# Pair products of 40 fields: all loads of x on one queue without a wait, and the first group projected side by side

### Which function is being tuned?

```python
xw = jnp.einsum('bfd,de->bfe', inputs, w)
p = xw[:, PAIR_I, :] * inputs[:, PAIR_J, :]     # PAIR_I, PAIR_J = np.triu_indices(40, k=1)
y = p.reshape(B, -1)
```

### What does the change do?

All four loads of x are issued by SyncE one behind the other, with no wait between: fields 0 to 7 of the first tile, its other fields, the second tile (10,240 bytes for each partition), then the last two tiles (20,480 bytes for each partition; before, the last three came as one load of 30,720). ScalarE's queue carries w alone. The first group of fields is projected by sides: the two even fields, which need the lower copy of w, as soon as that has landed, then the two odd ones; ScalarE copies each side by itself, and VectorE's first two fields wait for one side each. Every later tile follows one order (turn the next group, project this one), where before the order of the first tile was used for all. TensorE waits for the second tile and for the last two by themselves.

```diff
--- before.py
+++ after.py
@@ -72,9 +72,12 @@
         w_landed = [sem("w_landed0"), sem("w_landed1")]
         x_first_early_landed = sem("x_first_early_landed")
         x_first_late_landed = sem("x_first_late_landed")
+        x_second_landed = sem("x_second_landed")
         x_rest_landed = sem("x_rest_landed")
         turned = sem("turned")
         turned_copied = sem("turned_copied")
+        side_projected = sem("side_projected")
+        side_ready = sem("side_ready")
         projected = sem("projected")
         xw_ready = sem("xw_ready")
         chunk_ready = sem("chunk_ready")
@@ -85,10 +88,10 @@
         @block.sync
         def _(sp):
             sp.dma_start(x_sb[:, 0:early], x_rows[:, 0:early]).then_inc(x_first_early_landed, DMA_DONE)
-
-            for landed in w_landed:
-                sp.wait_ge(landed, DMA_DONE)
-            sp.dma_start(x_sb[:, row:tiles * row], x_rows[:, row:tiles * row]).then_inc(x_rest_landed, DMA_DONE)
+            sp.dma_start(x_sb[:, early:row], x_rows[:, early:row]).then_inc(x_first_late_landed, DMA_DONE)
+
+            sp.dma_start(x_sb[:, row:2 * row], x_rows[:, row:2 * row]).then_inc(x_second_landed, DMA_DONE)
+            sp.dma_start(x_sb[:, 2 * row:tiles * row], x_rows[:, 2 * row:tiles * row]).then_inc(x_rest_landed, DMA_DONE)
 
             for c, pairs in enumerate(chunk_pairs):
                 slot = c % SLOTS
@@ -114,6 +117,17 @@
                     last = nc.tensor.transpose(xT_ps[g % 2][:, k, :], x_sb[:, t * row + at:t * row + at + P], ident[:, :])
                 last.then_inc(turned, 1)
 
+            def project_first():
+
+                pe.wait_ge(turned_copied, 1)
+                for side, landed in enumerate(w_landed):
+                    pe.wait_ge(landed, DMA_DONE)
+                    d_rows = slice(side * dim, (side + 1) * dim)
+                    for pair in range(GROUP // PAIR):
+                        last = nc.tensor.matmul(xw_ps[0][:, side, pair * dim:(pair + 1) * dim],
+                                                xT_sb[d_rows, 0, pair, :], w_twice[d_rows, :], start=True, stop=True)
+                    last.then_inc(side_projected, 1)
+
             def project(t, g):
 
                 pe.wait_ge(turned_copied, t * groups + (g + 1))
@@ -124,26 +138,33 @@
                                             xT_sb[d_rows, g % 2, pair, :], w_twice[d_rows, :], start=True, stop=True)
                 last.then_inc(projected, 1)
 
-            def tile_of_groups(t):
+            def first_tile():
                 pe.wait_ge(x_first_early_landed, DMA_DONE)
-                for g in range(EARLY_GROUPS):
-                    turn(t, g)
-                for landed in w_landed:
-                    pe.wait_ge(landed, DMA_DONE)
-                for g in range(EARLY_GROUPS):
-                    project(t, g)
+                turn(0, 0)
+                turn(0, 1)
+                project_first()
+                project(0, 1)
                 pe.wait_ge(x_first_late_landed, DMA_DONE)
-                turn(t, EARLY_GROUPS)
+                turn(0, EARLY_GROUPS)
                 for g in range(EARLY_GROUPS, groups):
+                    if g + 1 < groups:
+                        turn(0, g + 1)
+                    project(0, g)
+
+            def later_tile(t):
+                turn(t, 0)
+                for g in range(groups):
                     if g + 1 < groups:
                         turn(t, g + 1)
                     project(t, g)
 
-                pe.wait_ge(x_rest_landed, DMA_DONE)
-
             pe.wait_ge(ident_ready, 1)
-            for t in range(tiles):
-                tile_of_groups(t)
+            first_tile()
+            pe.wait_ge(x_second_landed, DMA_DONE)
+            later_tile(1)
+            pe.wait_ge(x_rest_landed, DMA_DONE)
+            for t in range(2, tiles):
+                later_tile(t)
 
         @block.scalar
         def _(act):
@@ -152,7 +173,8 @@
                 nc.scalar.copy(xT_sb[:, g % 2, :, :], xT_ps[g % 2][:, :, :]).then_inc(turned_copied, 1)
 
             def copy_projected(t, g):
-                act.wait_ge(projected, t * groups + (g + 1))
+
+                act.wait_ge(projected, t * groups + g)
                 if t > 0:
 
                     act.wait_ge(chunk_ready, group_last_chunk[(t - 1) * groups + g] + 1)
@@ -162,22 +184,36 @@
                     xw_ps[g % 2][:, :, 0:GROUP // PAIR * dim].rearrange(
                         "p side (pair e) -> p side pair e", e=dim)).then_inc(xw_ready, 1)
 
-            def copy_tile(t):
-                for g in range(EARLY_GROUPS):
-                    copy_turned(t, g)
-                for g in range(EARLY_GROUPS):
-                    copy_projected(t, g)
-                copy_turned(t, EARLY_GROUPS)
+            def copy_first_side(side):
+                act.wait_ge(side_projected, side + 1)
+                nc.scalar.copy(
+                    xw_sb[:, 0:GROUP * dim].rearrange("p (pair side e) -> p side pair e", side=PAIR, e=dim)[:, side, :, :],
+                    xw_ps[0][:, side, 0:GROUP // PAIR * dim].rearrange("p (pair e) -> p pair e", e=dim)).then_inc(side_ready, 1)
+
+            def copy_first_tile():
+                copy_turned(0, 0)
+                copy_turned(0, 1)
+                for side in range(PAIR):
+                    copy_first_side(side)
+                copy_projected(0, 1)
+                copy_turned(0, EARLY_GROUPS)
                 for g in range(EARLY_GROUPS, groups):
+                    if g + 1 < groups:
+                        copy_turned(0, g + 1)
+                    copy_projected(0, g)
+
+            def copy_later_tile(t):
+                copy_turned(t, 0)
+                for g in range(groups):
                     if g + 1 < groups:
                         copy_turned(t, g + 1)
                     copy_projected(t, g)
 
             for h, landed in enumerate(w_landed):
                 act.dma_start(w_twice[h * dim:(h + 1) * dim, :], w).then_inc(landed, DMA_DONE)
-            act.dma_start(x_sb[:, early:row], x_rows[:, early:row]).then_inc(x_first_late_landed, DMA_DONE)
-            for t in range(tiles):
-                copy_tile(t)
+            copy_first_tile()
+            for t in range(1, tiles):
+                copy_later_tile(t)
 
         @block.vector
         def _(dve):
@@ -188,9 +224,11 @@
                 if c >= SLOTS:
                     dve.wait_ge(slot_free[slot], DMA_DONE * (c // SLOTS))
                 for t, i, start in chunk:
-                    if i % GROUP == 0:
-
-                        dve.wait_ge(xw_ready, t * groups + (i // GROUP + 1))
+                    if t == 0 and i < PAIR:
+                        dve.wait_ge(side_ready, i + 1)
+                    elif (t > 0 or i > 0) and i % GROUP == 0:
+
+                        dve.wait_ge(xw_ready, t * groups + i // GROUP)
                     later = fields - 1 - i
                     at = (start - chunk_start[c]) * dim
                     x_at = t * row + (i + 1) * dim
```

### Where does the old version spend its time?

How to read it: one execution, slowest core, us unless ns; L and a number is a source line. 1 busy time by engine, 2 the same in 40 slices (tenths; PEclk the granted TensorE clock), 3 DMA queues, 4 the chain that set the end, 5 groups by cost and what they waited for, 6 DMA issues and landing times.

```text
span 256.0 us, 1145 instructions
## 1 busy us (share of the span) xinstructions
PE 64.9 (25%) x400; PEld 49.5 (19%) x400; DVE 218.8 (85%) x156; ACT 28.0 (11%) x81; POOL 0.7 (0%) x6
## 2 busy tenths in 40 slices
PE   4898331204360144051700513403000000000000
PEld 3677221103240123031600312302000000000000
DVE  0899999999999999999999999999999999930000
ACT  3442110110210101011200110103000000000000
POOL 1000000000000000000000000000000000000000
DMA  6999999999999999999999999999999999999995
GB/s 218 410 345 441 438 435 418 439 451 441 424 428 445 432 425 446 430 416 445 413 444 441 417 449 435 420 445 431 425 445 430 438 428 435 427 439 439 418 439 226
DMA packets 3909, 107.58 MB, mean 420 GB/s; under 512 B 576, under 2 KB 576, under 8 KB 704
## 3 DMA queue, kind: packets, MB, share of 16 engines
q1 hardware_dynamic: 3600, 106.43, 97.0%
q10 hardware_dynamic: 304, 1.08, 1.3%
HBM read 5.28 MB, written 102.24 MB: 420 GB/s over the span
## 4 chain that ended last, share of the span: by engine, by line
DVE 83%; DMA 2%; issue 2%; ACTq 0%; DVEq 0%
DVE products L197 83%; DMA x_sb<-x_dram 2%; ACTq L177 0%; DVEq L50 0%; DVEq L193 0%
## 5 line engine op out<-in xcount | busy, mean ns | idle before, releaser
L197 DVE TENSOR_TENSOR products<-xw_sb,x_sb 128x2496 f32<-128x2496 f32 (+12 forms) x156 | 218.8, 1481 | 7.5 <-DMA x_sb<-x_dram 7.5
L123 PE MATMUL xw_ps<-w_twice,xT_sb 64*128 64x64 f32 x320 | 42.6, 428 | 107.8 <-ACT xT_sb L152 107.3
L123 PEld LDWEIGHTS xw_ps<-w_twice,xT_sb 64*128 64x128 f32 x320 | 36.7, 321 | 119.5 <-ACT xT_sb L152 112.9
L159 ACT COPY xw_sb<-xw_ps 128x256 f32<-128x256 f32 x40 | 15.0, 376 | 143.1 <-DVE products L197 132.0
L114 PE MATMUL xT_ps<-ident,x_sb 128*128 128x128 f32 x80 | 25.4, 440 | 4.3 <-DMA x_sb<-x_dram 4.3
L152 ACT COPY xT_sb<-xT_ps 128x256 f32<-128x256 f32 x40 | 14.9, 381 | 3.8 <-PE xT_ps L114 3.6
L114 PEld LDWEIGHTS xT_ps<-ident,x_sb 128*128 128x128 f32 x80 | 12.7, 210 | 8.0 <-issue 3.5
L152 ACT ACT_TABLE_LOAD x1 | 1.3, 1283 | 2.6 <-issue 2.6
L105 POOL TENSOR_SCALAR_AFFINE_SELECT ident<-ident 128x128 f32<-128x128 f32 x1 | 0.3, 294 | 0.2 <-POOL ident L103 0.2
L103 POOL MEMSET ident<- 128x128 f32 x1 | 0.2, 205 | 0.3 <-POOLq L214 0.3
L214 POOL MEMSET const-bfloat16-1.0<- 128x1 bf16 x1 | 0.1, 102 | 0.0
## 6 DMA issues: line engine op xcount, KB each, us to landing
out_dram<-products SPq DMA_DIRECT2D x3, 5088.0 KB, 25.0
out_dram<-products SPq DMA_DIRECT2D x2, 5120.0 KB, 24.9
out_dram<-products SPq DMA_DIRECT2D x2, 4992.0 KB, 26.9
out_dram<-products SPq DMA_DIRECT2D x2, 4960.0 KB, 17.4
out_dram<-products SPq DMA_DIRECT2D x2, 4896.0 KB, 17.7
out_dram<-products SPq DMA_DIRECT2D x2, 4672.0 KB, 23.7
out_dram<-products SPq DMA_DIRECT2D x2, 3840.0 KB, 22.1
out_dram<-products SPq DMA_DIRECT2D x1, 4736.0 KB, 20.1
```

The source lines that it names most:

```text
L123: last = nc.tensor.matmul(xw_ps[g % 2][:, side, pair * dim:(pair + 1) * dim], xT_sb[d_rows, g % 2, pair, :], w_twice[d_rows, :], start=Tru ...
L159: nc.scalar.copy(xw_sb[:, g * GROUP * dim:(g + 1) * GROUP * dim].rearrange("p (pair side e) -> p side pair e", side=PAIR, e=dim), xw_ps[g ...
L197: last = nc.vector.tensor_tensor(products[slot][:, at:at + later * dim].rearrange("p (j e) -> p j e", e=dim), xw_sb[:, i * dim:(i + 1) * d ...
```

### How fast was the old version?

| what | value |
| --- | --- |
| time, median of 3 runs | 257.54 us (257.44 to 258.56) |
| time of the profiled execution | 257.84 us |
| its span in the trace | 256.0 us |
| VectorE busy | 218.8 us (85%) |
| TensorE busy, matmul | 64.9 us (25%) |
| ScalarE busy | 28.0 us (11%) |
| DMA, moved and mean rate | 107.58 MB, 420 GB/s |
| VectorE's idle time before its first product | 7.5 us, ended by a load of x |

### What was expected?

The prediction took the DMA engines, not VectorE, to bound the kernel. Its savings of 0.6 + 0.1 + 0.2 = 0.9 us gave 256.6 us, with a range of 255.2 to 258.1 us.

### What happened to the run time?

New time over old: 0.9967, so close to no change.

The changed kernel takes 256.89 us (median of 14 runs, 256.67 to 256.99) against 257.55 us before (14 runs). The medians differ by 0.66 us, or 0.26%; the ratio worked out over all runs is 0.9967, or 0.33% less, with a 95% interval of 0.9959 to 0.9975. That is a small gain clear of noise and inside the band that the prediction called "within 0.5%". The profiled execution took 256.93 us, its span is 255.1 us.

The account below looks back on a forecast made before the run.

Parts of the forecast that it names:

- within 0.5%: Whole kernel: the forecast's middle band, a time within 0.5% of the kernel before, given a chance of 0.57.
- the DMA engines as the bound: Second slice to last but one: DMA engines set the time at about 434 GB/s; VectorE, at 475 GB/s, runs ahead.
- 0.7 us for the first loads: Start: 0.27 MB more moved in the first 5 us saves 0.6 us; 7 to 9 us adds 0.1 us.
- 0.2 us back from the slow third slice: Third slice, 345 GB/s with busy engines: shorter packets might return part of its 1.3 us, 0.2 us counted.
- an earlier start of VectorE "is worth nothing at the end": Start: VectorE begins near 6 us instead of 7.55, saving nothing because stores were already waiting behind x.
- 258.9 us, because loads alone are slow: Loads of x: all 5.3 MB at 338 GB/s take 15.7 us instead of 12.2, about 1.4 us of it new.

### Why the time fell by about 0.3%, and where the prediction was right and wrong

**The main cause.** The 16 DMA engines bound this kernel: from about 24 us on they move 434 GB/s at a full share, so the time is set by bytes and by what the engines lose in the first 24 us. Against that rate, with all of x issued without a wait by 2.66 us, they lost 2.16 us in the first 12 us instead of 3.66. After that they lost 0.62 us more than before. The balance, 0.88 us, is the difference of the two profiled executions; the medians of all runs differ by 0.66 us (257.55 to 256.89 us).

**What the first 12 us won.** Of the 1.5 us, 0.6 is less idle time (a share of 0.89 instead of 0.84) and 0.9 is faster packets (the rate divided by that busy share is 400 GB/s instead of 358; below it is called the rate over the share). Both come with the new loads: the kernel before with these loads alone moved 354 GB/s at a share of 0.89, the old loads with the new projection 307 at 0.84. The single queue is not what does it: with fields 8 to 39 of the first tile on ScalarE's queue and no wait for w, the engines still moved 346 GB/s at 0.86. It goes with the dropped wait and the earlier issue of the last three tiles. Why packets run faster then stays open.

**It takes both halves of the change.** With the new loads alone the kernel took 257.70 us (0.9997 of before), with the projection by sides and the new order of later tiles alone 257.77 us (0.9992). The reason is w: beside the stream of x, the second half of w lands 5.95 us after its issue at 1.30 us, where before each half took 2.8 us. A kernel that waits for both starts VectorE at 9 us, later than the 7.55 us before, and then the DMA engines run dry at large chunks. Projecting by sides lets VectorE start at 6.32 us on the half that is there. With that start undone alone, the kernel took 257.52 us.

**Right: the DMA engines as the bound.** The prediction took them for the limit, not VectorE, which heads the chain of waits at 83%. Leaving out 1.31 MB of load, with all instructions kept, took 2.04 us off; the bytes are worth 3.0 us, and the rest turned into idle time (a DMA share of 0.71 between 20 and 24 us).

**Too small: 0.7 us for the first loads.** The prediction had the engines move 1.0 MB in the first 5 us instead of 0.73, worth 0.6 us, and gave 0.1 us to the stretch after it. They moved 1.14 MB (228 GB/s), worth 0.9 us, and 448 instead of 413 GB/s from 5 to 12 us, another 0.6 us. It worked its 0.6 us out as engines that are full from 2.7 us on. But a share of 0.56 in the first 5 us is already 2.8 us of busy time, more than the 2.3 us that it gave the engines after the change: what it counted had to be faster packets, and it gave no reason for those.

**Wrong for the stage, if not for the slice: 0.2 us back from the slow third slice.** The prediction hoped that shorter packets would speed up the slice from 12.8 to 19.2 us. In the strip its rate went from 345 to 355 GB/s, which is worth 0.1 to 0.2 us, but over the whole of 12 to 20 us, where loads turn into stores, the loss rose from 1.09 to 1.33 us. Packet size does nothing there (256.86 and 256.90 us with last loads of 10,240 and 2,560 bytes for each partition). What matters is stores queued behind the last loads. With the first store queued at 9.11, 11.77 and 13.65 us, the rate over the share from 12 to 20 us was 366, 385 and 428 GB/s, and in the last case the packets were at full speed.

**Wrong as an argument: an earlier start of VectorE "is worth nothing at the end".** The reasoning was that VectorE makes 475 GB/s of products and stores take 434, so it runs ahead. That compares rates and forgets that a chunk is stored whole, so the lead has a size. Delaying VectorE's start from 6.32 to 8.85 us by one wait cost 0.63 us, about the whole gain. With smaller chunks and a start at 8.98 us nothing was lost from 24 us on (256.48 us). A delay of 2.1 us behind the first product, with the last three tiles in one load, cost about 0.1 us by the medians (257.02 us). So the step from 7.55 to 6.3 us, which the prediction had in mind, may well be worth nothing, though no run has the new loads with a start at 7.55 us. What it missed is that without the projection by sides the start would have been at 9 us, since w comes late. It came out near the time because it gave VectorE an early start in any case.

**Did not happen: 258.9 us, because loads alone are slow.** In the kernel whose first store was queued only at 13.65 us, loads alone ran at 451 GB/s from 4 to 12 us.

The predicted 256.6 us was 0.3 us too low, inside the range. In the account of the two traces three errors in the terms (+0.8 us on the first loads, -0.4 us at the turn to stores, and about -0.4 us after 20 us) cancelled, and the sum of 0.9 us fits that pair. That is luck: a total that fits doesn't confirm its terms.

What stays open is the mechanism by which queued stores slow the loads ahead of them. The Trainium skill, "DMA: Bandwidth & Descriptors", section "Two DMAs through the same engine are not ordered", says that the descriptors of one queue are pipelined and that an engine's read and write sides are separate queues. If an engine could for that reason begin on a store while its loads are unfinished, the two would meet there. The trace is compatible with that and does not show it.

### What carries over to other kernels?

Where stores saturate the DMA engines, count what they lose in the first stretches, by share and by rate, before looking at the engine that heads the chain: its lead matters once a store's chunk is late, and smaller early chunks need less lead (with them the kernel with the late start went from 257.52 to 256.48 us). Put loads that something waits for on one queue in the order of need; a small load on another queue beside a stream of large packets can land many microseconds late. Hold the first store until the last loads are nearly through: here that and smaller chunks together took another 0.4% off (255.86 us). Held until they had landed, with the large chunks, it cost more than it gave (257.33 us).

### What did the runs show of the hardware?

- Loads with stores queued behind them in the same queue were slow here. In the changed kernel the rate over the share was 291 GB/s from 12 to 16 us; with no store queued it was 420, and with the first store queued at 13.65 us it was 426. Loading the last two tiles behind the second store moved the slow stretch to 20 to 32 us (343 GB/s over the share from 20 to 24).
- Two queues did not land their loads in the order of issue. 1,024 KB issued on ScalarE's queue at 1.96 us, beside 3,840 KB on SyncE's issued by 2.1 us, took 13.6 us to land; on SyncE's queue, ahead of them, it took 5.1 us. The Trainium skill, "DMA: Bandwidth & Descriptors", section "Queues, rings and completion order", says that each engine takes turns between queues packet by packet. Turns of 8,192 bytes against 20,480 would fit this, with w's packets of 256 bytes taking ScalarE's turns before them (its second half landed 7.9 us after its issue), but the trace bears out no more than the order of landing.
- The steady rate of stores was 433 to 434 GB/s. The same page, section "Where 436 GB/s comes from", gives 435 GB/s as the ceiling of the fabric, which the trace agrees with over long stretches. Short ones can read higher (451 GB/s from 4 to 12 us), since a packet counts where it starts.
